# Routed experts in tiles of 128 rows, with row-major down products and a row store in memory

## The diff under test

- Tiles have 128 rows; there are 15 (8 and 7 spare), 1920 rows in all where there were 1472.
- Down products have the tile as the stationary operand and the weights, 256 columns, as the moving one: 4 products a tile that give rows, so nothing is turned afterwards. The shared experts' down products do the same, and the halving of their sum is folded into their inputs.
- Only the first 4 tiles are formed by dispatch. GpSimd scatters the normalised rows into a memory buffer, cleared earlier; SyncE loads the rows of each later tile, and TensorE turns them.
- The gate logits are fp32r products with the gate's weights in two parts side by side (16 columns).
- The low parts of the first shared expert are all made by VectorE, and dispatch 0 comes after two of that expert's down steps.

```diff
@@ -44,8 +44,8 @@
 NSH = 2
 FH = 512
 KF = FH // P
-TILE = P // 2
-NSPARE = 15
+TILE = P
+NSPARE = 7
...
+        sp.wait_ge(self.made, 1)
+        sp.dma_start(self.rows.rearrange("(n p) d -> p n d", p=P),
+                     self.xn[:, 0, :].unsqueeze(1).broadcast_to([P, SLOTS // P, D])).then_inc(self.cleared, 16)
 
     def load_experts(self, sp):
         for e in range(EARLY_EXPERTS):
             sp.dma_start(self.resident[:, e, :], self.k.dram["moe_w"][NSH + e]).then_inc(self.early_loaded, 16)
 
...
     def loaded(self, sp):
+        sp.wait_ge(self.cleared, 16)
...
@@ -778,6 +788,9 @@
         last.then_inc(self.xt_done, 1)
 
     def rows_high(self, act, b, bank):
+        if b == 0:
+            act.wait_ge(self.small_loaded, 16 * 4)
+            act.activation(self.gw_parts[:, :, 0:NE], self.gw[:], ACT.Copy).then_inc(self.gwh_done, 1)
         act.wait_ge(self.xt_done, b + 1)
...
-    GROUP = 4
+    GROUP = 2
     SPAN = GROUP * TILE
-    NGROUPS = -(-NTILES // GROUP)
-    NPAIRS = -(-NTILES // 2)
+    NCHIP = 2
+    FORMED = NCHIP * GROUP
+    XROWS = 4
...
         def load_next(i):
-            sp.dma_start(next_raw[i][:], dram["attn1_w"][NEXT[i]]).then_inc(next_loaded[i], 16)
-
-        def store_rows(q):
-            n = min(P, SLOTS - q * P)
-            sp.wait_ge(yrow_done, q + 1)
-            sp.dma_start(ahead.outs[q * P:q * P + n, :], yrow[q % 2][0:n, :]).then_inc(y_stored[q % 2], 16)
+            sp.dma_start(next_raw[i][:], dram["attn1_w"][NEXT[i]]).then_inc(next_loaded[max(i - 1, 0)], 16)
+
+        def store_rows(t):
+            sp.wait_ge(yrow_done, t + 1)
+            sp.dma_start(ahead.outs[t * P:(t + 1) * P, :], yrow[t % 2][:]).then_inc(y_stored[t % 2], 16)
+
+        def load_rows(t):
+            n = t - FORMED
+            if n >= XROWS:
+                sp.wait_ge(row_turned, n - XROWS + 1)
+            sp.dma_start(xrow[n % XROWS][:], ahead.rows[t * P:(t + 1) * P, :]).then_inc(x_loaded[n % XROWS], 16)
 
         load_expert(4)
         load_expert(5)
-        load_next(0)
-        load_next(1)
...
+        sp.wait_ge(px_done, NCHIP)
+        sp.wait_ge(scattered, 16 * 2 * NB)
+        for t in range(FORMED, FORMED + XROWS):
+            load_rows(t)
         sp.wait_ge(shared_down, 1)
         load_expert(6)
         load_expert(7)
-        for q in range(NPAIRS):
-            store_rows(q)
-            if q == NPAIRS - 3:
-                sp.wait_ge(px_done, NGROUPS)
+        load_next(0)
+        load_next(1)
+        for t in range(NTILES):
+            store_rows(t)
+            if t > 0 and t + FORMED + XROWS - 1 < NTILES:
+                load_rows(t + FORMED + XROWS - 1)
+            if t == NTILES - 4:
+                sp.wait_ge(row_turned, NTILES - FORMED)
                 load_next(2)
         sp.wait_ge(w12_done, NSPARE)
         sp.wait_ge(w3_done, NSPARE)
         load_next(3)
-        for q in range(2):
-            sp.wait_ge(y_stored[q], 16 * (NPAIRS // 2))
+        for i in range(2):
+            sp.wait_ge(y_stored[i], 16 * ((NTILES + 1 - i) // 2))
 
     def gpsimd(pool):
-        def low_part(h):
-            pool.wait_ge(ghi_done, h + 1)
-            pool.tensor_tensor(g_lo[0][:, h, :], g[0][h % 2][:], g_hi[0][:, h, :].bitcast(F32), ALU.subtract).then_inc(glo_pool, 1)
-
-        low_part(2)
-        low_part(3)
-        pool.wait_ge(y_stored[0], 16 * (NPAIRS // 2))
-        pool.wait_ge(y_stored[1], 16 * (NPAIRS // 2))
+        pool.wait_ge(slots_done, 1)
+        for n in range(2 * NB):
+            pool.indirect_dma_start(ahead.rows, bass.IndirectOffsetOnAxis(ap=slot_row[:, n:n + 1], axis=0),
+                                    ahead.xn[:, n % NB, :], None).then_inc(scattered, 16)
+        for i in range(2):
+            pool.wait_ge(y_stored[i], 16 * ((NTILES + 1 - i) // 2))
         for b in range(NB):
             for c in range(2):
                 n = c * NB + b
...
                 bias = b12[:, NSH + t, f:f + 1] if t < NE else b12_spare[:, t - NE, f:f + 1]
-                last = act.activation(ts[t % 2][:, f, :], p1[u % 2][:, f * TILE:(f + 1) * TILE], ACT.Silu, bias=bias)
+                last = act.activation(ts[:, f, :], p1[u % 2][:, f * TILE:(f + 1) * TILE], ACT.Silu, bias=bias)
             last.then_inc(silu_done, 1)
 
         def rows_in(n):
-            if n > 1:
-                act.wait_ge(up_done, unit_of(GROUP * (n - 1)))
             act.wait_ge(px_done, n + 1)
             act.activation(xg[n % 2][:], x_bank, ACT.Copy).then_inc(xg_done, 1)
 
+        def row_in(t):
+            n = t - FORMED
+            act.wait_ge(row_turned, n + 1)
+            act.wait_ge(up_done, unit_of(t - FORMED) + 1)
+            act.activation(xg[t // 2 % 2][:, :, t % 2 * P:(t % 2 + 1) * P], turn_bank, ACT.Copy).then_inc(row_done, 1)
+
         def results(t):
             act.wait_ge(tile_down, t + 1)
-            if t // 2 > 0:
-                act.wait_ge(turn_done, t // 2)
-            n = t % 2
-            act.activation(ys[:, :, n * TILE:(n + 1) * TILE], y_bank[:, :, n * TILE:(n + 1) * TILE], ACT.Copy).then_inc(ys_done, 1)
+            if t >= 2:
+                act.wait_ge(y_stored[t % 2], 16 * (t // 2))
+            act.activation(yrow[t % 2][:], y_bank, ACT.Copy).then_inc(yrow_done, 1)
 
         def load_owner(i):
...
@@ -1044,13 +1077,14 @@
         rows_in(0)
         for t in range(NTILES):
             gate_tile(t)
-            if t % GROUP == 0 and t // GROUP + 1 < NGROUPS:
-                rows_in(t // GROUP + 1)
+            if t + 1 < NCHIP:
+                rows_in(t + 1)
+            if FORMED <= t + 2 < NTILES:
+                row_in(t + 2)
             if t > 0:
                 results(t - 1)
-            for i in (2 * t, 2 * t + 1):
-                if i < NSPARE:
-                    load_owner(i)
+            if t < NSPARE:
+                load_owner(t)
             if 0 <= t + 1 - NE < NSPARE:
                 copy_down(t + 1 - NE)
         next_high(0, 0)
...
         second()
         product_shared(0, 0)
+        tokens_low()
         product_shared(0, 1)
         slots()
         hidden_lo(0, 0)
@@ -1235,34 +1263,28 @@
         hidden_lo(0, 1)
         product_shared(0, 2)
         weights()
+        hidden_lo(0, 2)
+        owner_of_spares()
         product_shared(0, 3)
-        owner_of_spares()
-        places(1, range(NB))
+        hidden_lo(0, 3)
         dve.wait_ge(wtt_done, 1)
         dve.tensor_scalar(wt, mixed[0:EC, :], 1.0, None, ALU.mult).then_inc(wt_done, 1)
+        places(1, range(NB))
         for t in range(NTILES):
             product_tile(t)
             if t == 0:
                 dve.wait_ge(owners_done, 1)
             if 0 <= t + 2 - NE < NSPARE:
                 copy_up(t + 2 - NE)
-            for i in (2 * t, 2 * t + 1):
-                if i < NSPARE:
-                    spare_bias(i)
...
@@ -1300,7 +1320,7 @@
                 s = slice(b * P, (b + 1) * P)
                 for c in range(KD):
                     for part in (x_hi, x_lo):
-                        last = pe.matmul(logit_bank[:, b * NE:(b + 1) * NE], part[:, c, s].bitcast(F32), gw[:, c, :],
+                        last = pe.matmul(mixed[:, 2 * b * NE:2 * (b + 1) * NE], part[:, c, s], ahead.gw_parts[:, c, :],
                                          start=c == 0 and part is x_hi, stop=c == KD - 1 and part is x_lo)
             last.then_inc(gl_done, 1)
 
...
@@ -1321,15 +1341,12 @@
             last.then_inc(up_done, 1)
 
         def down_shared(e, f):
-            if e or f < 2:
-                pe.wait_ge(glo_done, 2 * e + f + 1)
-            else:
-                pe.wait_ge(glo_pool, f - 1)
-            hi, lo = (w[e][:, O3:].rearrange("p (f d) -> p f d", f=KF) for w in (w_hi, w_lo))
-            for n in range(KD):
-                d = slice(n * P, (n + 1) * P)
-                last = three_pass(pe, po[n][:], hi[:, f, d], lo[:, f, d], g_hi[e][:, f, :], g_lo[e][:, f, :],
-                                  e == 0 and f == 0, e == NSH - 1 and f == KF - 1)
+            pe.wait_ge(glo_done, KF * e + f + 1)
+            hi, lo = (w[e][:, O3 + f * D:O3 + (f + 1) * D] for w in (w_hi, w_lo))
+            for b in range(NB):
+                s = slice(b * P, (b + 1) * P)
+                last = three_pass(pe, sums[b], g_hi[e][:, f, s], g_lo[e][:, f, s], hi, lo,
+                                  e == 0 and f == 0 and b % 2 == 0, e == NSH - 1 and f == KF - 1 and b % 2 == 1)
             if f == KF - 1:
                 last.then_inc(shared_down, 1)
 
...
@@ -1353,7 +1368,9 @@
 
         def up_tile(t):
             u = unit_of(t)
-            if t % GROUP == 0:
+            if t >= FORMED:
+                pe.wait_ge(row_done, t - FORMED + 1)
+            elif t % GROUP == 0:
                 pe.wait_ge(xg_done, t // GROUP + 1)
             products_read(u)
             if t >= NE:
@@ -1380,29 +1397,27 @@
                 w = resident[:, t, O3:]
             w = w.rearrange("p (f d) -> p f d", f=KF)
             if t > 0:
```

(164 more changed lines are left out.)

38 lines of the change are left out of this document (13 added, 25 removed).

## The program it belongs to

```python
x = x + _L0_attn_ref(_layernorm(x), ...)
x = x + _L0_xattn_ref(_layernorm(x), ctx_1024, ctx_1024)
x = x + _L0_ffn_ref(_layernorm(x), ...)       # the change is here
x = x + _L1_attn_ref(_layernorm(x), ...)
x = x + _L1_xattn_ref(ctx_1024, _layernorm(x), ...)
x = x + _L1_ffn_ref(_layernorm(x), ...)

def _L0_ffn_ref(x, gate_w, gate_b, rw1, ..., sb3):      # D, H = (256, 512); E, S, K = (8, 2, 2)
    def _swiglu_stacked(x, w1, b1, w2, b2, w3, b3):
        p1 = jnp.einsum('btd,ndh->nbth', x, w1) + b1[:, None, None, :]
        p2 = jnp.einsum('btd,ndh->nbth', x, w2) + b2[:, None, None, :]
        glu = jax.nn.silu(p1) * p2
        return jnp.einsum('nbth,nhd->nbtd', glu, w3) + b3[:, None, None, :]
    scores = jax.nn.softmax(x @ gate_w + gate_b, axis=-1)
    weights, indices = jax.lax.top_k(scores, K)
    routed_all = _swiglu_stacked(x, rw1, rb1, rw2, rb2, rw3, rb3)
    ...
    routed = jnp.sum(weights[..., None] * gathered, axis=2)
    shared = _swiglu_stacked(x, sw1, sb1, sw2, sb2, sw3, sb3).mean(axis=0)
    return shared + routed
```

## The kernel as it stood

| what | value |
|---|---|
| time, median of 3 runs (lowest to highest) | 504.94 us (502.82 to 505.96) |
| the profiled execution | 504.42 us, span 502.7 us |
| spans of the cores | 479.2 to 502.7 us; only cores 2 and 4 are over 485 us |
| TensorE (PE) busy | 450.1 us, 90% |
| VectorE (DVE) busy | 300.3 us, 60% |
| ScalarE (ACT) busy | 210.1 us, 42% |
| GpSimd (POOL) busy | 66.1 us, 13% |
| mean granted TensorE clock | 0.912 on core 2, 0.959 on core 0 |
| share of the chain that ended last | PE 58%, DVE 14%; up products of the tiles (L1371) 19%, their down products (L1390) 9%, dispatch (L1350) 3% |

### One profiled run, no edit

How to read it: one execution, slowest core, us unless ns; L and a number is a source line. 1 busy time by engine, 2 the same in 40 slices (tenths; PEclk the granted TensorE clock), 3 DMA queues, 4 the chain that set the end, 5 groups by cost and what they waited for, 6 DMA issues and landing times.

```text
span 502.7 us, 7879 instructions; the slowest of 8 cores (479.2 to 502.7 us)
## 1 busy us (share of the span) xinstructions
PE 450.1 (90%) x2863; PEld 391.2 (78%) x2864; DVE 300.3 (60%) x739; ACT 210.1 (42%) x446; POOL 66.1 (13%) x97
## 2 busy tenths in 40 slices
PE   3899999698999999999999993799989799999664
PEld 2667677586899999999999982577889677999432
DVE  5687864537412227444534278658786887867494
ACT  3840577434110022343334353275354463555253
POOL 5251221001100000000000026601020500000000
PEclk9999999759855589999999997699999999999888
DMA  7910880093520000000000235500010600000001
GB/s 179 286 44 0 240 264 2 11 290 117 158 95 0 12 1 22 1 23 9 15 12 12 95 110 168 168 0 0 2 43 1 251 3 0 1 1 0 0 2 42
DMA packets 10922, 33.67 MB, mean 67 GB/s; under 512 B 3514, under 2 KB 6404, under 8 KB 8708
## 3 DMA queue, kind: packets, MB, share of 16 engines
q1 hardware_dynamic: 10500, 32.13, 20.7%
q0 software_dynamic: 384, 1.05, 0.7%
HBM read 31.14 MB, written 2.03 MB: 66 GB/s over the span
## 4 chain that ended last, share of the span: by engine, by line
PE 58%; DVE 14%; issue 4%; ACT 2%; POOL 1%; POOLq 0%; DVEq 0%; ACTq 0%
PE c_p L1371 19%; PE c_yb L1390 9%; PE c_mixed L1350 3%; PE d_pj L114 2%; PE e_sc L2191 2%; PE d_pj L115 2%; PE d_pj L116 2%; PE e_po L2220 2%; PE e_pj L114 1%; PE c_mixed L1303 1%; PE e_pj L115 1%; PE e_pj L116 1%; DVE w_attn_lo L1222 1%; PE d_pkv L1787 1%; PE c_p L114 1%
## 5 line engine op out<-in xcount | busy, mean ns | idle before, releaser
L1371 PE MATMUL c_p<-cu_xg,cw_w 128*128 128x64 f32 x480 | 56.0, 275 | 0.0
L1371 PEld LDWEIGHTS c_p<-cu_xg,cw_w 128*128 128x128 f32 x480 | 54.8, 192 | 0.0
L1371 PE MATMUL c_p<-cu_xg,cr_resident 128*128 128x64 f32 x256 | 42.9, 347 | 0.0
L1190 DVE SCALAR_TENSOR_TENSOR cu_tg<-c_p,cz_b_spare,cu_ts 128x64 f32<-128x64 f32 x60 | 12.9, 278 | 50.2 <-ACT cu_ts L993 50.2
L1371 PEld LDWEIGHTS c_p<-cu_xg,cr_resident 128*128 128x128 f32 x256 | 42.4, 262 | 0.0
L965 POOL DMA_INDIRECT cy_yg<-moe_outs,cz_slot_row x8 | 10.8, 1345 | 172.9 <-DMA moe_outs<-cu_yrow 170.8
L1190 DVE SCALAR_TENSOR_TENSOR cu_tg<-c_p,ca_b,cu_ts 128x64 f32<-128x64 f32 x32 | 6.9, 278 | 44.1 <-ACT cu_ts L993 44.1
L1390 PE MATMUL c_yb<-cu_tg,cw_w 128*128 128x64 f32 x240 | 28.7, 273 | 0.0
L993 ACT ACTIVATE cu_ts<-c_p,cz_b_spare 128x64 f32<-128x64 f32 x60 | 13.9, 314 | 35.4 <-PE c_p L1371 35.4
L1390 PEld LDWEIGHTS c_yb<-cu_tg,cw_w 128*128 128x128 f32 x240 | 28.0, 192 | 0.0
L993 ACT ACTIVATE cu_ts<-c_p,ca_b 128x64 f32<-128x64 f32 x32 | 7.4, 314 | 43.3 <-PE c_p L1371 43.3
(11 more groups left out here) (428 smaller groups left out, 1147.5 us busy)
## 6 DMA issues: line engine op xcount, KB each, us to landing
cr_resident<-in_moe_w SPq DMA_DIRECT2D x8, 1536.0 KB, 12.9
ca_raw<-in_moe_w SPq DMA_DIRECT2D x2, 1536.0 KB, 16.0
cl_next_raw<-in_attn_w SPq DMA_DIRECT2D x2, 1024.0 KB, 17.4
moe_outs<-cu_yrow SPq DMA_DIRECT2D x11, 128.0 KB, 1.7
cn_next_raw<-in_attn_w SPq DMA_DIRECT2D x1, 1024.0 KB, 5.4
cm_next_raw<-in_attn_w SPq DMA_DIRECT2D x1, 1024.0 KB, 5.6
es_wall<-in_L_xattn_Wkv SPq DMA_DIRECT2D x1, 1024.0 KB, 7.4
fw_w_raw<-in_L_ffn_w_gate SPq DMA_DIRECT2D x1, 1024.0 KB, 4.8
```

The source lines that it names most:

```text
L1190: last = dve.scalar_tensor_tensor(tg[t % 2][:, f, :], p2[u % 2][:, f * TILE:(f + 1) * TILE], bias, ts[t % 2][:, f, :], ALU.add, ALU.mult)
L1371: last = pe.matmul(to[u % 2][:, f * TILE:(f + 1) * TILE], w[:, n, c, f * P:(f + 1) * P], xg[t // GROUP % 2][:, c, r], start=c == 0, stop=c ...
```

## A guess before measuring

TensorE was taken to bound the kernel, through the routed tiles' up and down products. Terms: 504.9 - 42.4 - 7.8 - 3 - 1 + 0.6 + 1.5 = 452.8 us; predicted 452 us, range 430 to 461.

## Timing with the edit

The edit saved 13.3% of the run time.

| | before | after |
|---|---|---|
| time, median (lowest to highest) | 503.98 us (502.82 to 505.96) | 436.9 us (434.31 to 440.63) |
| ratio after to before | | 0.867, 95% interval 0.859 to 0.876 |
| profiled execution, span | 504.42 us, 502.7 us | 434.35 us, 432.5 us |
| spans of the 8 cores | 479.2 to 502.7 us | 428.4 to 432.5 us |
| median core of the profiled execution | 483.3 us | 429.5 us |

The last two lines split the gain in two. The median core became 53.8 us faster, and the slowest core lost another 16.4 us of its distance to it. These are the profiled executions. In the four executions of the kernel after, the slowest core was 1.7, 3.0, 7.4 and 8.8 us above the median core; the two larger distances belong to the executions of 439.45 and 440.63 us, where one core has a mean granted clock of 0.928 beside about 0.95 on the others.

The account below looks back on a forecast made before the run.

Parts of the forecast that it names:

- eight fewer tile steps: Routed tiles, slowest core: 23 tiles of 5.30 us become 15, which is 42.4 us less.
- the columns cost nothing: Routed up step: the weight load sets the pace, so 128 rows still take 3.57 us.
- Four placing products (dispatches) fewer: Dispatch of the routed tiles: six times become two, 4 x 1.96 = 7.8 us less.
- the logits at 3 us: Gate logits: 32 instructions 0.21 us apart at the half clock become 16, perhaps 3 us less.
- loss to stores: Stores of rows: queueing behind 5 MB of weights may cost 1 to 2 us; 1.5 in the sum.
- the turn back of the shared sum: Shared experts: the final turn back of their sum is gone, 1 us less.
- the 0.6 us for the shared down products: Shared experts: their down products cost about 0.6 us more.
- VectorE and ScalarE don't hold up the steps: Routed tiles: some 2.5 us of their work between up and down is hidden by the next 3.57 us up step.
- The other outcome that the prediction named: Routed up steps: time goes with columns, 6.83 to 7.1 us each, ending near 511 us; slower by over 1%: chance 0.02.
- 20 us of a half-clock stretch would stay: Routed tiles: cores 2 and 4 run some 43 us at half clock, about 20 us of the time, expected on some core.
- the case that it goes: Routed tiles: if the half-clock stretch goes from every core, the time is near 430 us.

## Review

### Why the prediction was right in its mechanism and 15 us too high

The forecast was 452 us (430 to 461) and the kernel takes 436.9 us, down from 503.98 us. Because single cores are held back at a lower clock at varying places, the time is told in two parts: that of the median of the 8 cores, and how far the slowest core is above it.

**The main cause: eight fewer tile steps, each as long as before.** The prediction said that an up step of 32 plain fp32 instructions takes 3.57 us with 128 columns as it did with 64. It does: 3.57 us in both traces at the full clock. A down step stays at 1.73 us, for 128 rows and not 64. So 15 steps replace 23 at 5.3 to 5.5 us each. With the changed kernel set to 23 tiles of 128 rows, and everything else of the change kept, the median core took 475.5 us where it takes 430.1 us with 15: 45.4 us, of the 54.3 us that the change brings on a median core (484.4 to 430.1 us; the 484.4 and 475.5 us are from one chip and the 430.1 us from another). Within the traces of core 0, at the full clock throughout and with the waits for a store taken off, the 8 steps are 44.2 us. The forecast for this term was 42.4 us, with a step of 5.30 us; in the changed kernel most steps hold a turn of rows of 0.22 us as well, 5.52 us in all, and for 8 tiles that is the 1.8 us between the two.

**Why the columns cost nothing.** Plain fp32 instructions are 0.11 us apart at the full clock with 64, 128 and 130 columns, and the logits' instructions with 8 columns are 0.21 us apart at the 1.2 GHz level, the same pace at half the clock. What is constant in all of them is the load of 128 weight columns ahead of each. The Trainium skill (TensorE: Matmul & The Clock Gate, LDWEIGHTS (loading the stationary operand)) puts a weight load at its number of columns over 1.2, in ns. For 128 columns that makes an estimate of 107 ns. The traces agree at the full clock, with 0.111 us for 64, 128 and 130 moving columns; at the 1.2 GHz level they show 0.21 us, twice that. With 256 moving columns, as in the new down step, an instruction takes 0.216 us, so from there on the columns count; at that rate (0.84 ns a column, an estimate from this one length) 128 columns take 0.108 us, and 128 rows would be about the longest tile whose up step costs no more than one of 64. That the load sets the pace is inferred from these lengths; no run changed the load alone.

**Dispatch and logits.** Four placing products (dispatches) fewer were put at 7.8 us, and the logits at 3 us. The logits fell from 6.97 to 3.56 us on core 0, since an fp32r product is one instruction where a plain fp32 product is two, at the same 0.21 to 0.22 us each at the lower level. The routed tiles on core 0 went from 134.6 to 86.7 us, 47.9 us less, where the prediction's tile and dispatch terms less its loss to stores give 48.7 us. Those parts of the sum held within a microsecond. The 1 us for the turn back of the shared sum and the 0.6 us for the shared down products had no place on the path: TensorE idles behind them on core 0, 7.9 us before and 10.2 us after, until the next layer's rows are normalised.

**VectorE and ScalarE don't hold up the steps.** In the changed kernel the up and down steps follow each other with no idle time but one wait, as forecast. The other outcome that the prediction named, an up step that grows with its columns to 6.83 to 7.1 us and a time of 511 us, did not come: the step stayed at 3.57 us. Its sum was also loose, as the prediction's own terms give 501 to 506 us, and the rest was put on late rows without a number.

**Too small: the stores behind the weight loads.** The prediction gave 1 to 2 us. The store of tile 0 took 16.3 to 17.5 us to land behind 5 MB of loads, TensorE waited 2.5 to 3.7 us for it, and on cores 1, 2, 4 and 7 the clock fell to the 1.2 GHz level for 3 to 7 us. With the last two loads (2 MB) issued after the stores of tiles 4 and 6, both the wait and that fall were gone. The tiles took 2.8 us less on core 0, which had only had the wait, and 6.5 us less on core 4, which had had both; the median core was at 427.8 us, some 2 us better.

**The step that failed: that 20 us of a half-clock stretch would stay.** In the profiled execution before, TensorE of cores 2 and 4 ran from 134 to 179 us at the 1.2 GHz level, the other cores hardly or not at all, and these two ended 19 us behind the median core. The prediction left that in its starting time of 504.9 us and expected it to stay on some core; for the case that it goes it named a time near 430 us. With the changed kernel the slowest core was 1.7 to 8.8 us above the median one in four executions, 5 us in the median of them. That is about 14 us of the miss of 15.9 us (452.8 less 436.9). The rest is 1 us more gain on the median core (53.2 us where the terms add up to 52.1 us) and 1 us of a lower time before (503.98 us where 504.9 us was assumed). The measured time lies in the range because its lower end stood for this case.

The stretch doesn't belong to that place. With only the first placing product moved as in the change and the tiles left at 64 rows, the time was 505.17 us beside 505.0 us, and the slowest core lost its 20 us between 22 and 68 us, in the first attention. The kernel before without any edit, on a third chip, had its long stretches at 30 to 52 us on three cores and only some 4 us at 134 to 151 us.

How much of the smaller distance is the change's is open, but a smaller distance was seen on more than one chip. On the chip of most of the experiments the slowest core was 18.9 us above the median one for the kernel before (median of seven executions, 11.5 to 38.0 us) and 18.4 us with the moved placing product alone (six executions). It was 6.2, 8.7 and 8.9 us for three variants of the changed kernel: with the placing product put back, with the two loads later, and with 23 tiles (fifteen executions in all, 3.5 to 16.7 us). The variant with 23 tiles has tile steps for 133.4 us on core 0, nearly the 139.6 us of the kernel before, so the shorter tile stage doesn't look to be what makes the distance smaller. Which part of the change does, if one does, was not shown.

Nor does the gain carry over to every chip in full: on the third chip the changed kernel took 450.46 us beside 503.97 us, because in the profiled execution four cores ran at a granted clock of 0.81 for 160 us and ended about 15 us later than the other four. What decides when and where a core is held back is open.

### What to carry to other kernels

Compare how far apart a kernel's instructions are at two lengths of the moving operand; where the spacing is the same, longer rows cost nothing, and padding up to that length costs nothing (here 0.11 us an instruction from 64 to 130 columns, but 0.22 us at 256; 1472 rows became 1920 and the stage became 48 us shorter). Split the time of a kernel on many cores into the median core and the distance of the slowest one: a change of the work moves the first, and the second can hide or fake a gain of several per cent. Before large loads go into the queue that also carries small stores, ask which buffer waits for the store.

### What the runs showed of the hardware that wasn't expected

- A 128 KB store landed in 1.7 us as a rule, in up to 11.2 us behind 3 MB of loads in the same queue and in up to 17.5 us behind 5 MB.
